# A four-layer graph network: Strassen's seven products for the state terms of two gates

### What is the reference?

```python
state = prop_state
for _ in range(N_STEPS):                       # 5 steps
    s_in = state @ in_W.T + in_b
    s_out = state @ out_W.T + out_b
    a_in = Af @ s_in
    a_out = AfT @ s_out                        # the adjacency matrix is symmetric
    a = jnp.concatenate([a_in, a_out, state], axis=-1)
    r = jax.nn.sigmoid(a @ r_W.T + r_b)
    z = jax.nn.sigmoid(a @ z_W.T + z_b)
    joined = jnp.concatenate([a_in, a_out, r * state], axis=-1)
    h_hat = jnp.tanh(joined @ h_W.T + h_b)
    state = (1.0 - z) * state + z * h_hat
```

### Which lines change?

For r and z, two chunks and the two halves of the features make a 2 by 2 block product of the state with the gate's weights. It is now done by seven block products in place of eight. Its right sides are the mixes that the sums already use; its left sides are four combinations of weight blocks, made once by VectorE during the third layer (`folded_weights`). For each gate and pair of chunks, ScalarE copies three partial products and VectorE makes three additions; a result bank then gets its six matmuls with the sums. VectorE adds the bias to all sixteen r and z results of a step. The banks form two groups of four that r and z of successive pairs use in turn. GpSimd makes the mixes and their low parts in steps one to four. The mixes of the first step's start, which were not needed by columns before, are made by VectorE and ScalarE during the first sums (eight mixes, eight high parts, eight low parts), behind a wait for the store of the residual. The rest of the diff shifts semaphore counts.

```diff
@@ -299,6 +306,18 @@
         MIX_SLOT = (0, 0, 1, 0, 1, 0, 1, 0)
+        GROUP = (((0, 3, 2, 1), (4, 7, 5, 6)), ((4, 7, 5, 6), (0, 3, 2, 1)))
+        RESULTS = ((1, 0, 1), (0, 0, 2), (0, 1, 3), (1, 1, 0))
+        RESULT_OF = {r[:2]: i for i, r in enumerate(RESULTS)}
+        H_BANK = ((0, 2), (1, 3), (4, 5), (4, 5))
         def mixed_place(n):
...
@@ -480,6 +499,69 @@
             pool.wait_ge(m_used, H * T)
             g.memset(NROW[:, :], 0.0).then_inc(bn_zero, 1)
+            def gates_mixed(step):
...
+                def mix_low(n):
+                    pool.wait_ge(mix_hi, (step + 2) * 8 + n + 1)
+                    g.tensor_tensor(CT[n][:, 1, :], CF[:, MIX_SLOT[n], :], CT[n][:, 0, :], ALU.subtract)\
+                        .then_inc(mix_lo, 1)
+                def mix_three(n, c):
+                    pool.wait_ge(new_f, step * (K * NC) + K * (c + 1))
+                    slot_free(n, MIX_SLOT[n])
+                    g.tensor_tensor(CF[:, MIX_SLOT[n], :], state(0, c), state(1, c), ALU.subtract).then_inc(mix_f, 1)
...
+                mix_three(0, 0)
+                mix_low(0)
+                mix_one(1, 1)
+                mix_two(2, 1)
+                mix_low(1)
+                mix_low(2)
+                mix_four(3, 1)
+                mix_three(4, 2)
+                mix_low(3)
+                mix_low(4)
+                mix_one(5, 3)
+                mix_two(6, 3)
+                mix_low(5)
+                mix_four(7, 3)
+                mix_low(6)
+                mix_low(7)
+            for step in range(STEPS - 1):
+                gates_mixed(step)
         LN_BEGUN = 6
...
@@ -810,17 +892,39 @@
                     pe.wait_ge(w3_lo, 8)
                     pe.wait_ge(v_hi, 1)
-            def gate_tensor(bank, gate, k2, c, state, cols, first):
-                o = slice(k2 * P, (k2 + 1) * P)
+            def gate_sums(bank, gate, k2, c, last):
                 for k in range(K):
                     for a, b in PARTS:
-                        t_.matmul(PS[:, bank, :], WQG[gate][:, a, k, o], QT[:, b, k, c * CH:(c + 1) * CH],
-                                  start=(first and k == 0 and a == b == 0), stop=False, skip_group_check=True)
+                        mm = t_.matmul(PS[:, bank, :], WQG[gate][:, a, k, k2 * P:(k2 + 1) * P],
+                                       QT[:, b, k, c * CH:(c + 1) * CH], start=False,
+                                       stop=(last and k == K - 1 and a == 1), skip_group_check=True)
+                return mm
+            def reset_tensor(bank, k2, c):
                 for k in range(K):
                     for a, b in PARTS:
-                        mm = t_.matmul(PS[:, bank, :], WSG[gate][:, a, k, o], state[:, b, k, cols],
+                        mm = t_.matmul(PS[:, bank, :], WSG[2][:, a, k, k2 * P:(k2 + 1) * P], RSB[:, c % 2, b, k, :],
                                        start=False, stop=(k == K - 1 and a == 1), skip_group_check=True)
+                return mm
+            def plain(gate, k, k2):
+                return lambda a: WSG[gate][:, a, k, k2 * P:(k2 + 1) * P]
+            def folded(gate, m):
+                return lambda a: VG[gate][:, a, m, :]
+            def whole(k, c):
+                return lambda b: HT[:, b, k, c * CH:(c + 1) * CH]
+            def mix(n):
+                return lambda b: CT[n][:, b, :]
+            def state_product(bank, wt, state, first):
+                for a, b in PARTS:
+                    mm = t_.matmul(PS[:, bank, :], wt(a), state(b), start=(first and a == b == 0), stop=False,
+                                   skip_group_check=True)
                 return mm
             def product(bank, left, right, i0, i1, first=False):
...
@@ -984,32 +1088,69 @@
                 def chunk_read(c):
                     return step * (K * NC) + max(i for i, q in enumerate(QUADS) if q[1] == c) + 1
-                def rz(c):
-                    pe.wait_ge(q_lo[0], chunk_read(c))
-                    for gate in range(2):
-                        for k2 in range(K):
-                            bank = gate * K + k2
-                            if c == 0:
-                                pe.wait_ge(q_lo[0], bank_read(bank))
-                            else:
-                                pe.wait_ge(rz_set, step * (4 * (NC - 1)) + 4 * (c - 1) + bank + 1)
-                            gate_tensor(bank, gate, k2, c, HT, slice(c * CH, (c + 1) * CH), c == 0).then_inc(rz_mm, 1)
+                def front(p, gate):
+                    g = 6 * step + 2 + 2 * p + gate
+                    b1, _, b7, b5 = GROUP[p][gate]
+                    if p == 0:
+                        for bank in (b1, b7, b5):
+                            pe.wait_ge(q_lo[0], bank_read(bank))
+                    elif gate == 0:
+                        pe.wait_ge(rz_act, step * (4 * NC) + 2 * NC)
+                    else:
+                        pe.wait_ge(h_act, step * (K * NC) + 2 * K)
+                    if step == 0:
+                        pe.wait_ge(mix_hi, 8 + 4 * (p + 1))
+                        pe.wait_ge(mix_lo, 8 + 4 * (p + 1))
+                    state_product(b1, plain(gate, 1, 0), whole(1, 2 * p + 1), True).then_inc(p1_mm, 1)
+                    state_product(b7, folded(gate, 3), mix(4 * p + 1), True).then_inc(p7_mm, 1)
+                    state_product(b5, folded(gate, 1), mix(4 * p), True).then_inc(p5_mm, 1)
+                    pe.wait_ge(p1_cp, g + 1)
+                    state_product(b1, folded(gate, 2), mix(4 * p + 2), False).then_inc(p6_mm, 1)
+                def result(p, gate, i):
+                    u = 18 * step + 6 + 3 * (2 * p + gate)
+                    o, k2, place = RESULTS[i]
+                    bank = GROUP[p][gate][place]
+                    if gate == 0:
+                        pe.wait_ge(q_lo[0], chunk_read(2 * p + o))
+                    if i == 0:
+                        state_product(bank, plain(gate, 0, 0), whole(0, 2 * p + 1), False)
+                    elif i == 1:
+                        pe.wait_ge(u_sum, u + 1)
+                        state_product(bank, folded(gate, 0), whole(0, 2 * p), False)
+                    elif i == 2:
+                        pe.wait_ge(u_sum, u + 3)
+                    else:
+                        state_product(bank, plain(gate, 0, 1), mix(4 * p + 3), False)
+                    gate_sums(bank, gate, k2, 2 * p + o, True).then_inc(rz_mm, 1)
                 def hg(c):
-                    pe.wait_ge(rs_hi, step * (K * NC) + K * (c + 1))
-                    pe.wait_ge(rs_lo, step * (K * NC) + K * (c + 1))
+                    n = step * (K * NC) + c // 2 * 4 + (3 if c % 2 == 0 else 4)
+                    pe.wait_ge(rs_hi, n)
+                    pe.wait_ge(rs_lo, n)
                     for k2 in range(K):
                         pe.wait_ge(hg_set, step * (K * NC) + K * c + k2 + 1)
-                        gate_tensor(4 + k2, 2, k2, c, RSB[:, c % 2], slice(0, CH), False).then_inc(h_mm, 1)
-                rz(0)
-                rz(1)
-                hg(0)
-                rz(2)
-                hg(1)
-                rz(3)
-                hg(2)
+                        gate_sums(H_BANK[c][k2], 2, k2, c, False)
+                        reset_tensor(H_BANK[c][k2], k2, c).then_inc(h_mm, 1)
+                for p in range(2):
+                    front(p, 0)
+                    result(p, 0, 0)
+                    front(p, 1)
+                    for i in range(1, 4):
+                        result(p, 0, i)
+                    for i in range(4):
+                        result(p, 1, i)
+                    hg(2 * p)
+                    if p == 0:
+                        hg(1)
+                pe.wait_ge(rz_act, step * (4 * NC) + 3 * NC)
                 if not last:
                     pe.wait_ge(back_in[0], (step + 1) * 16 * 4)
                     for j in range(2):
...
@@ -1205,39 +1357,56 @@
                         .then_inc(o1_hi, 1)
...
+                                         scale=vcol[:, 2 * K + k2:2 * K + k2 + 1])
+                def products_copied(p, gate, part):
+                    g = 6 * step + 2 + 2 * p + gate
+                    b1, b2, b7, _ = GROUP[p][gate]
+                    if part == 0:
+                        if p == 0:
+                            act.wait_ge(q_lo[0], step * (K * NC) + [q[0] for q in QUADS].index(b2) + 1)
+                        act.wait_ge(p1_mm, g + 1)
+                        a_.activation(PS[:, b2, :], PS[:, b1, :], ACT.Copy).then_inc(p1_cp, 1)
+                    elif part == 1:
+                        act.wait_ge(p7_mm, g + 1)
+                        if p or gate:
+                            act.wait_ge(u_sum, 18 * step + 6 + 3 * (2 * p + gate))
+                        a_.activation(GP[:, 0, :], PS[:, b7, :], ACT.Copy).then_inc(u_cp, 1)
+                    else:
+                        act.wait_ge(p6_mm, g + 1)
```

(239 more changed lines are left out.)

117 lines of the change are left out of this document (52 added, 65 removed).

### Where does the old version spend its time?

One profiled execution on the slowest core, in us unless ns is written; L12 is line 12 of the kernel. 1 busy time (PEld: TensorE's weight loads), 2 busy tenths in 40 slices (PEclk: granted clock), 3 DMA queues, 4 the chain that ended last, 5 costly groups with the idle time before them and its releaser, 6 DMA issues.

```text
span 1028.3 us, 17396 instructions
## 1 busy us (share of the span) xinstructions
PE 991.8 (96%) x7189; PEld 586.3 (57%) x7189; DVE 657.1 (64%) x1116; ACT 577.3 (56%) x812; POOL 30.0 (3%) x52
## 2 busy tenths in 40 slices
PE   3979999999999999999999999999999999999998
PEld 2628999999954754654444444444444444444446
DVE  5797999999979683495347344553367234724456
ACT  5578799999581261282565236632655246523654
POOL 4021110000000000000000000000000000000000
PEclk9999999999999999999999999999999999999999
DMA  8920111230141040033003300240013201232002
GB/s 153 107 91 2 44 43 63 73 115 28 56 99 16 2 79 5 1 68 98 1 11 57 77 1 6 47 83 11 1 36 67 42 1 21 54 70 82 1 0 83
DMA packets 106889, 48.67 MB, mean 47 GB/s; under 512 B 90037, under 2 KB 103738, under 8 KB 105786
## 3 DMA queue, kind: packets, MB, share of 16 engines
q1 hardware_dynamic: 103738, 43.36, 17.0%
q0 software_dynamic: 2304, 4.20, 4.1%
q10 hardware_dynamic: 768, 0.00, 0.0%
HBM read 34.88 MB, written 4.26 MB: 38 GB/s over the span
## 4 chain that ended last, share of the span: by engine, by line
PE 76%; DVE 10%; ACT 2%; issue 1%; DVEq 0%; ACTq 0%
PE ps L830 22%; PE ps L818 15%; PE ps L822 15%; PE ps L572 11%; PE ps L623 4%; PE ps L756 4%; DVE arena L1495 3%; DVE arena L1482 2%; PE ps L713 1%; DVE arena L1427 1%; PE ps L733 1%; PE ps L966 1%; PE ps L627 1%; DVE arena L1433 0%; ACT arena L534 0%
## 5 line engine op out<-in xcount | busy, mean ns | idle before, releaser
L830 PE MATMUL ps<-arena 128*128 128x512 fp8e4 x1120 | 243.7, 379 | 2.0 <-issue 1.8
L1106 ACT ACTIVATE arena<-arena 128x2048 fp8e4<-128x2048 f32 x96 | 184.1, 1988 | 7.7 <-PE ps L756 6.0
L830 PEld LDWEIGHTS ps<-arena 128*128 128x128 f16 x1120 | 109.3, 98 | 134.7 <-issue 1.5
L818 PE MATMUL ps<-arena 128*128 128x512 f16 x720 | 175.0, 379 | 0.0
L822 PE MATMUL ps<-arena 128*128 128x512 f16 x720 | 175.0, 379 | 0.0
L756 PE MATMUL ps<-arena 128*128 128x132 f16 x2048 | 126.1, 222 | 4.2 <-DVE arena L1427 4.1
L756 PEld LDWEIGHTS ps<-arena 128*128 128x128 fp8e4 x2048 | 120.7, 98 | 6.2 <-issue 3.4
L818 PEld LDWEIGHTS ps<-arena 128*128 128x128 f16 x720 | 70.4, 98 | 85.0
L822 PEld LDWEIGHTS ps<-arena 128*128 128x128 f16 x720 | 70.4, 98 | 85.0
L572 PE MATMUL ps<-arena 128*128 128x512 fp8e4 x512 | 110.8, 379 | 0.0
L1229 ACT ACTIVATE arena<-ps,b_col 128x512 f32<-128x512 f32 x80 | 54.7, 684 | 67.1 <-PE ps L822 41.0
(11 more groups left out here) (161 smaller groups left out, 1006.4 us busy)
## 6 DMA issues: line engine op xcount, KB each, us to landing
arena<-source_scores SPq DMA_DIRECT2D x8, 1024.0 KB, 4.7
arena<-in_adj_t POOLq DMA_DIRECT2D x16, 256.0 KB, 20.5
arena<-arena SPq DMA_TRANSPOSE x160, 2.5
arena<-in_x SPq DMA_DIRECT2D x2, 1024.0 KB, 7.6
residual<-arena SPq DMA_DIRECT2D x1, 2048.0 KB, 7.7
arena<-residual SPq DMA_DIRECT2D x1, 2048.0 KB, 8.2
out<-arena SPq DMA_DIRECT2D x8, 256.0 KB, 2.2
arena<-in_l_r_t SPq DMA_DIRECT2D x3, 256.0 KB, 6.4
```

Of the source, the lines that this page charges most:

```text
L818: t_.matmul(PS[:, bank, :], WQG[gate][:, a, k, o], QT[:, b, k, c * CH:(c + 1) * CH], start=(first and k == 0 and a == b == 0), stop=False, ...
L830: mm = t_.matmul(PS[:, bank, :], left(i, s), right(i), start=(first and i == i0 and s == 0), stop=(i == i1 - 1 and s == 1), skip_group_che ...
L1106: a_.activation(MS[:, n % NM, :], SBC[h % 2], ACT.Relu, scale=BIG, bias=BIGS[:, h, t:t + 1], saturate=False).then_inc(y_act, 1)
```

### How fast was the old version?

| before | value |
|---|---|
| median time | 1031.33 us |
| the profiled execution | 1030.16 us |
| its span | 1028.3 us |
| granted clock of TensorE, mean | 0.998 of full speed |
| TensorE matmul (PE) busy | 991.8 us, 96% |
| VectorE (DVE) busy | 657.1 us, 64% |
| ScalarE (ACT) busy | 577.3 us, 56% |
| GpSimd (POOL) busy | 30.0 us, 3% |
| the five steps | from about 480 us to the end |
| gate matmuls with the state (L822) | 720, first at 499.6 us, last at 1004.9 us |

### Did it help?

The edit cost 1.2% of the run time.

The changed kernel took 1042.51 us (1040.92 to 1043.76), the kernel before 1031.09 us beside it. The ratio is 1.0115, with a 95% interval of 1.0104 to 1.0127. In the profiled executions the spans are 1041.9 and 1028.3 us.

A forecast was written before the change was run, and what follows sets the result against it. The prediction took TensorE to bound the five steps: 1031.3 less 12.9 for removed matmuls, plus 4 x 0.6 for late candidate banks and 0.2 for preparations, about 1021 us, with a range of 1017.5 to 1027.5.

The forecast's parts named there:

- The matmuls removed: Gates of five steps: 24 matmuls with the state become 21, removing 60 of 720 at 0.2158 us, or 12.9 us.
- The form itself: Seven products in the gates: added copies, additions and biases fall on other engines, which should mostly keep up with TensorE.
- a bank of the last candidate: Second pair: the last chunk's candidate waits for banks tanh must free, about 1 us late in four steps; summed as 4 x 0.6.
- Its case for a slower kernel: VectorE and ScalarE late over 3 us every step, also through GpSimd's reads; about 1035 us, chance 0.09 for slower by over 0.2%.
- The change of step: From the last chunk's state to the next step's sums: GpSimd's slowness should be hidden; no term in the sum.
- GpSimd's mixes after the last chunk: Some 8 us at about 1.27 us an operation; the sums reach the first more than 20 us after that chunk's state.
- 7 to 11 us: VectorE's busy time in each 20 us window of the gates, where TensorE was busy throughout.
- The clock: Gates: TensorE taken as busy at the full granted clock in every 20 us window; no term in the sum.
- The sum: Whole kernel: 1031.3 - 12.9 + 4 x 0.6 + 0.2, about 1021 us.
- the preparations: Third layer and first sums, ahead of the first gates: cost 0 to 1 us, entered as 0.2.

### Why was the prediction wrong?

**The matmuls removed: right.** The prediction said that 60 matmuls of 512 columns at 0.2158 us go, 12.9 us. The count is exact. With six transposes a step left out of the changed kernel it took 1025.6 us against 1030.8 of the kernel before, so the saving does reach the end once TensorE is not kept waiting.

**The form itself: right, with one term too large.** The prediction feared that copies, additions and waits for banks would hold TensorE up inside the gates. There TensorE waited 1.0 us in total, four times about 0.25 us for a bank of the last candidate. The forecast had named this place, said about 1 us late in its text, and put 0.6 us on each of the four in its sum. Its case for a slower kernel, over 3 us of such waits in every step, did not come true; the kernel got slower by another path.

**The change of step: the step that failed.** The prediction looked at GpSimd's mixes after the last chunk, found 20 us of room, and held them hidden; that held for those mixes. It took no account of SyncE's transposes of the second and third chunk, which is to put their lateness at nothing. Fourteen of them run one behind the other, about 1.3 us apart, and the last must have landed 19.0 us after the next step's first product. Before, it landed at 18.0 us, in one of four steps at 18.9. In the changed kernel it landed at 24.5, so 5.5 us were lost at each of four changes of step. This is the main cause of the outcome: TensorE waited 14.5 us for transposes, where it had not waited at all. With only six of the transposes left out the kernel took 1025.6 us in place of 1042.5.

The transposes were late for two reasons. The larger is the order of the second pair. Before, the queue began 10.1 us ahead of the first product, because the second chunk's update was done while TensorE worked on the last r and z. In the changed kernel VectorE does that update behind all of the second pair's r work, and ScalarE writes its high parts behind z's sigmoids, so the queue began 2.3 us behind the product. With GpSimd's operations cut to 16 columns, 3.4 of the 5.5 us were still lost, with no gap in the queue at the change looked at. With ScalarE's and VectorE's order changed so that the queue began another 7.4 us later the kernel took 1062.2 us. The smaller reason is the third chunk's update: its low parts were ready 12.2 us after the product in place of 5.4, and with GpSimd's operations cut to 16 columns at 8.8. Eight of the fourteen transposes stand behind them, so GpSimd's share of the lateness came in here.

The prediction took "7 to 11 us" of VectorE's time in 20 us for the gates. These were the first two windows of a step's gates. The third, which runs into the change of step, has VectorE at 13.87 us (busy us and count of PE, PEld, DVE, ACT, POOL, then granted clock, DMA share, GB/s):

```profile
763.00:783.00 20.00, 20.00 (x94) 9.03 (x93) 13.87 (x23) 9.85 (x17) 0.00 (x0) 1.00 0.20 40
```

**GpSimd: half right.** The forecast named its reads as a danger for VectorE, but only in the case against. With GpSimd's operations cut to 16 columns the kernel took 1034.7 us, 7 to 8 less; with GpSimd writing as long but hardly reading, 1036.0. So about 6 us are its reads, which stretched VectorE's low parts from 0.69 to as much as 1.81 us, and the difference for its own length is too small to be told apart. The mixes moved to GpSimd in the old kernel cost only 2 us (1032.8), since there the transposes had up to 1.0 us to spare and their queue ended 1.4 us later in three of the four steps. The Trainium skill, "GPSIMD Engine Reference", section "3.1 Elementwise — side-by-side cycle accounting", has GpSimd 1.96 times slower than VectorE for such an addition at 2048 columns; here it was 1.27 against 0.69 us at 512, 1.8 times.

**The clock: left out, and worth little.** The sum had no term for it. After standing still, TensorE ran some 3 us at half clock at each change of step. At the first three this fell into time in which it would have waited for the last transposes anyway; at the fourth it cost about 1.7 us.

**The sum.** Spans: 12.9 us saved, 21.8 us lost at four changes of step, 1.1 us ahead of the first gates and about 3.6 us behind the last change, 13.6 us net. At the end the trace shows 1.5 us of waiting for the last chunk's low parts and the 1.7 us of low clock. The 1.1 us ahead of the gates were not traced to a cause; the prediction had 0.2 in its sum for the preparations, and 0 to 1 as their range. That an earlier update of the second chunk would mend the kernel was expected later, and was also wrong: with it the kernel took 1044.0 us. The waits for transposes fell from 14.5 to 4.3 us, but TensorE then waited 14.9 us in the gates for the candidate's bias preset, behind r's delayed sigmoids.

### What carries over to other kernels?

When a change reorders stages, list every queue that reads their results, the DMA queue too, and compare when its first transfer can start with when its last one is needed. Count until the last has landed, and not until it is issued. Here fourteen transfers in line took 18.6 us and 1.2 us more to land, against the 19 us until that point, so the producer of the first of them, the second chunk's update, must be done ahead of the first product. The producer in the middle, the third chunk's update, has its own latest time. A slack of 1 us hides little: the same GpSimd work cost 2 us in one order and 7 to 8 in the other. And where VectorE is full, work moved to GpSimd relieves it only if VectorE's own operations then do not read SBUF twice beside it.

### What did the runs show of the hardware?

- VectorE operations with two inputs from SBUF (128x512, float32) take 0.69 us alone and up to 1.81 us beside a GpSimd operation that reads SBUF. The bias additions of the changed kernel, which take one of two tensors from PSUM, stayed at a mean of 751 ns. With GpSimd filling, and reading only 16 columns, the low parts took at most 705 ns.
- The transposes of one queue took 1.26 us each and followed each other about 1.3 us apart, however late they began: 14 of them took 18.6 us with no gap between them, and each landed 2.5 us after its issue (median). The Trainium skill, "DMA: Bandwidth & Descriptors", section "🔬 Latency and other measured facts", warns that two transposes in flight on different queues corrupt each other's output, so a second queue is no way out by that page; no run here tried it.
- A stop of TensorE of 3.2 us was followed by about 3 us at the lower clock, 1.2 GHz (granted 0.63 and 0.52 in two windows of 2 us), and in the second of these the busy share still reads 100%. Only the count of matmuls and the granted clock show it.
